# Gate sum by token on TensorE, deeper rings for residuals and fold stores, an extra pair of slots for the second block's x, and bare attention steps ahead of one W1

### What does this kernel compute?

```python
def ffn(x, U, V, W1, b1, W2, b2):
    h = relu(einsum('bsd,de->bse', x, W1) + b1)
    alpha = softmax(einsum('bse,ek->bsk', h, W2) + b2, axis=-1)   # K = 8 gates
    vx = einsum('krd,bsd->bskr', V, x)
    uvx = einsum('kdr,bskr->bskd', U, vx)
    return einsum('bsk,bskd->bsd', alpha, uvx)

def attn(x, Wq, Wk, Wv, q_to_latent, v_up, Wo):
    q_latent = einsum('bthd,hdl->bthl', (x @ Wq.T).reshape(B, T, H, D), q_to_latent)
    latent_k, latent_v = x @ Wk.T, x @ Wv.T
    # causal softmax(q_latent . latent_k), ctx over v_up of latent_v, then Wo
    return ctx.reshape(B, T, H * D) @ Wo.T

x = x + 0.5 * ffn(layernorm(x), U, V, W1, b1, W2, b2)
x = x + attn(layernorm(x), Wq, Wk, Wv, q_to_latent, v_up, Wo)
x = x + 0.5 * ffn(layernorm(x), U, V, W1, b1, W2, b2)
```

### What was edited?

Four parts. (1) Z is summed token-major: for each of the four hb tiles of a Z stage, four matmuls load 128 channels x 128 tokens of hb as weights and stream the 8 gate columns of W2 into 8 columns of ps_z, so ps_z ends with 128 tokens x (4 x 8) gates in place. The copy to zsb and the matmuls of ZT are gone, and W2 is no longer padded; what is left of ZT is VectorE's softmax, which reads ps_z. In phase 1 the order behind W1 becomes V0, Z3, ZT, V1, SP0, V2, SP1, V3. (2) The rings xa (residuals) and fo (fold stores) have four slots in place of three. (3) Pieces 9, 10, 14 and 15 of x (second block) go to the two slots of x1buf that pieces 4 and 5 used, beside the ring xs. (4) A token GAP of cost 16 stands in the fill ahead of the W1 of the second layer's first half, so that the steps there stand without fill.

```diff
--- before.py
+++ after.py
...
-    return ([('V', a, 0, 0)]
-            + [('Z', a, 3, 0), ('V', a, 1, 0), ('ZT', a, 0, 0),
-               ('V', a, 2, 0), ('SP', a, 0, 0), ('SP', a, 1, 0),
-               ('V', a, 3, 0)])
+    return [('V', a, 0, 0), ('Z', a, 3, 0), ('ZT', a, 0, 0), ('V', a, 1, 0),
+            ('SP', a, 0, 0), ('V', a, 2, 0), ('SP', a, 1, 0), ('V', a, 3, 0)]
...
 COST = {'QS': 0, 'QL': 0, 'XH': 0, 'F3': 0, 'SP': 0, 'A': 1, 'Z': 2, 'ZT': 1,
-        'T': 1, 'X3': 0, 'CT': 2, 'QT': 2}
+        'T': 1, 'X3': 0, 'GAP': 16, 'CT': 2, 'QT': 2}
 LAG = 3
...
             spent += COST.get(fill[0][0], 4)
-            o.append(fill.pop(0))
+            if fill[0][0] != 'GAP':
+                o.append(fill[0])
+            fill.pop(0)
     return o + fill + due
...
                  + wo[j + 1][6:])
-    fill += own[3] + x3[3] + w1_parts(8, 0, 8) + wo[4]
+    fill += own[3] + x3[3] + [('GAP', 0, 0, 0)] + w1_parts(8, 0, 8) + wo[4]
     fill += w1_parts(8, 8, 9) + own[4] + w1_parts(8, 9, 16) + v_parts(8)
...
+X1_PIECES = (9, 10, 14, 15)
+N_XS = {n: i for i, n in enumerate(
+    n for n in range(6, 64) if n not in X1_PIECES)}
+XS_LIST = list(N_XS)
 def count_of(*stages):
...
 SIGNALS = ('b1', 'r1', 'lnx', 'st', 'nb1', 'xh', 'w', 'relu', 'z',
-           'zev', 'zt', 'zte', 'sm', 'ez', 'v', 'sp', 'tp', 'st_', 'u', 'kvf',
+           'zte', 'sm', 'ez', 'v', 'sp', 'tp', 'st_', 'u', 'kvf',
            'x1', 'b2', 'fz', 'lnf', 'r2', 'fzv', 'kve', 'kn', 'kt', 'kte',
...
            'w1sv', 'wql', 'one')
-RINGS = {'xsl': 3, 'xsp': 6, 'xal': 3, 'fsl': 3, 'fos': 3, 'w1l': 16,
+RINGS = {'xsl': 3, 'xsp': 6, 'xal': 4, 'fsl': 3, 'fos': 4, 'w1l': 16,
          'x2l': 2, 'wrl': 4, 'yst': 4, 'x2s': 2, 'x2r': 4, 'xnd': 3,
...
         cb = sb('cb_sb', 768)
-        w2p = sb('w2p_sb', 512)
+        w2p = sb('w2p_sb', 128)
         cf = sb('cf_sb', 218, F32)
...
         vupt = sb('vupt_sb', 1024)
-        xa = [sb(f'xa{i}', 512, F32) for i in range(3)]
+        xa = [sb(f'xa{i}', 512, F32) for i in range(4)]
         x1buf = sb('x1buf', 2048, F32)
...
         xn = [sb(f'xn{i}', 1024) for i in range(3)]
-        zsb = sb('zsb', 512, F32)
         hb = [sb(f'hb{i}', 512) for i in range(4)]
...
         mix = sb('mix', 3072)
-        mix2 = sb('mix2', 1536)
+        mix2 = sb('mix2', 2048)
...
         fo = [mix[:, 2048 + 512 * i:2560 + 512 * i] for i in range(2)]
-        fo += [mix2[:, 1024:1536]]
+        fo += [mix2[:, 1024 + 512 * i:1536 + 512 * i] for i in range(2)]
         nmean = a_sb[0][:, 0:128]
...
                 return xs0[n], R['xsp'][n], 16
-            return xs[n % 3], R['xsl'][n % 3], 16 * (n // 3 - 1)
+            if n in X1_PIECES:
+                i = X1_PIECES.index(n)
+                return (xs0[4 + i % 2], R['xsp'][4 + i % 2],
+                        32 + 16 * (i // 2))
+            i = N_XS[n]
+            return xs[i % 3], R['xsl'][i % 3], 16 * (i // 3 + 1)
...
                     if b == 0 and a > 0:
-                        t.wait_ge(S['zev'], a)
+                        t.wait_ge(S['zte'], a)
                     for i in range(4):
                         m = 4 * b + i
-                        mm = t.matmul(ps_z[32 * i:32 * i + 32, :],
-                                      w2p[:, 32 * m:32 * m + 32],
-                                      hb[i][:, :],
-                                      start=(b == 0), stop=(b == 3),
-                                      tile_position=(0, 32 * i),
-                                      skip_group_check=True)
+                        for c in range(4):
+                            mm = t.matmul(ps_z[:, 8 * c:8 * c + 8],
+                                          hb[i][:, 128 * c:128 * c + 128],
+                                          w2p[:, 8 * m:8 * m + 8],
+                                          start=(m == 0 and c == 0),
+                                          stop=(m == 15),
+                                          skip_group_check=True)
                     mm.then_inc(S['z'], 1)
-                elif st == 'ZT':
-                    t.wait_ge(S['zev'], N_ZT[key])
-                    t.wait_ge(*free_of(key))
-                    pz = bank_of(key)
-                    for i in range(4):
-                        mm = t.matmul(pz[:, 8 * i:8 * i + 8],
-                                      zsb[:, 128 * i:128 * i + 128],
-                                      sel8, start=True, stop=True)
-                    mm.then_inc(S['zt'], 1)
                 elif st == 'V':
...
                     v.wait_ge(S['z'], 4 * n)
-                    if n > 1:
-                        v.wait_ge(S['zt'], n - 1)
-                    v.tensor_copy(zsb[:, :], ps_z[:, :]).then_inc(S['zev'], 1)
                     zs3 = zs[:, :].rearrange("p (t k) -> p t k", t=4)
...
                     base = 6 * (n - 1)
-                    v.wait_ge(S['zt'], n)
-                    v.tensor_tensor(zs[:, :], bank_of(key)[:, 0:32], b2r,
+                    v.tensor_tensor(zs[:, :], ps_z[:, 0:32], b2r,
                                     ALU.add).then_inc(S['zte'], 1)
...
                         i = N_XA[key] - 1
-                        v.wait_ge(R['xal'][i % 3], 16 * (i // 3 + 1))
+                        v.wait_ge(R['xal'][i % 4], 16 * (i // 4 + 1))
                         g, nn = b // 4, b % 4
-                        dst = xa[i % 3][:, :]
+                        dst = xa[i % 4][:, :]
                         if g == 3:
                             dst = x1buf[:, 512 * nn:512 * nn + 512]
+                            if nn == 0 and a == 0:
+                                v.wait_ge(S['xh2'], N_XN[('XN', 1, 7)])
                             if nn == 0 and a > 0:
...
                             dst, bank_of(key)[:, :], sg[a % 3][:, g:g + 1],
-                            xa[i % 3][:, :], ALU.mult,
+                            xa[i % 4][:, :], ALU.mult,
                             ALU.add).then_inc(S['x1'], 1)
...
                     v.wait_ge(S['fold'], N_FOLD[tok])
-                    if n >= 3:
-                        v.wait_ge(R['fos'][n % 3], 16 * (n // 3))
-                    v.tensor_copy(fo[n % 3],
+                    if n >= 4:
+                        v.wait_ge(R['fos'][n % 4], 16 * (n // 4))
+                    v.tensor_copy(fo[n % 4],
                                   bank_of(key)[:, :]).then_inc(S['fe'], 1)
...
                                          512 * (b % 4) + 512]
-                y.dma_start(out=xa[i % 3][:, :], in_=src).then_inc(
-                    R['xal'][i % 3], 16)
+                y.dma_start(out=xa[i % 4][:, :], in_=src).then_inc(
+                    R['xal'][i % 4], 16)
...
                     i = N_XN[key]
-                    if n >= 6:
+                    if n >= 4:
                         y.wait_ge(S['xh2'], i)
...
                                 R['xnd'][(i - 1) % 3], 16)
-                    if n >= 6 and n + 3 < 64:
-                        load_xs(n + 3)
+                    if n + 5 in X1_PIECES:
+                        load_xs(n + 5)
+                    if n in N_XS and N_XS[n] + 3 < len(XS_LIST):
+                        load_xs(XS_LIST[N_XS[n] + 3])
                 elif st == 'V' and a == 0 and b == 0:
-                    for i in range(3):
+                    for i in range(4):
                         load_xa(i)
...
                             ).then_inc(S['y9'], 16)
-                    if a < NB and N_XA[key] + 2 < len(XA_LIST):
-                        load_xa(N_XA[key] + 2)
+                    if a < NB and N_XA[key] + 3 < len(XA_LIST):
+                        load_xa(N_XA[key] + 3)
                 elif st == 'FZ':
...
                     y.wait_ge(S['fe'], n)
-                    y.dma_start(out=dst, in_=fo[(n - 1) % 3]).then_inc(
-                        R['fos'][(n - 1) % 3], 16)
+                    y.dma_start(out=dst, in_=fo[(n - 1) % 4]).then_inc(
+                        R['fos'][(n - 1) % 4], 16)
                 elif st == 'W1' and a == 6:
...
                     if b == 0:
-                        for i in range(3):
-                            y.wait_ge(R['fos'][i], 16 * ((66 - i) // 3))
+                        for i in range(4):
+                            y.wait_ge(R['fos'][i], 256)
                         y.wait_ge(S['w1sv'], 256)
...
```

More of the change, by code:

```diff
@@ L312 @@
            'WO': ('x2', N_WO), 'X3': ('x3e', N_X3), 'W1': ('relu', N_W1),
-           'ZT': ('zte', N_ZT), 'T': ('st_', N_T),
+           'T': ('st_', N_T),
            'KM0': ('km2', one(count_of('KM0'))),
@@ L344, in place_banks @@
             name = 'W'
-        elif st in M_STAGES or (st in ('W1', 'ZT', 'T') and a >= 8):
+        elif st in M_STAGES or (st in ('W1', 'T') and a >= 8):
             name = 'M' if i < FIRST_S else 'B' if i < FINAL_S else 'C'
-        elif st in ('KT', 'WU', 'ZT', 'T'):
+        elif st in ('KT', 'WU', 'T'):
             name = 'X'
@@ L386, in build @@
     wkv_in = di('wkv', [128, 16 * 128])
```

(7 more changed lines are left out.)

### What does the profiler show before the change?

One profiled execution on the slowest core, in us unless ns is written; L12 is line 12 of the kernel. 1 busy time (PEld: TensorE's weight loads), 2 busy tenths in 40 slices (PEclk: granted clock), 3 DMA queues, 4 the chain that ended last, 5 costly groups with the idle time before them and its releaser, 6 DMA issues.

```text
span 1431.8 us, 27181 instructions; the slowest of 8 cores (1407.0 to 1431.8 us)
## 1 busy us (share of the span) xinstructions
PE 1329.5 (93%) x9211; PEld 675.8 (47%) x9211; DVE 591.5 (41%) x1111; ACT 538.5 (38%) x997; POOL 90.5 (6%) x119
## 2 busy tenths in 40 slices
PE   3969999989999999997999999899989989999899
PEld 2435545445444444453454444455545545555444
DVE  5122263544645536634524256534633241125304
ACT  3311222231232323222311202576757868777110
POOL 3000100000000100100000001211101010000000
PEclk9988999999999999999999999999989999999999
DMA  9997873995995996989946435113451111228833
GB/s 207 180 184 147 148 198 76 176 228 105 220 204 154 193 179 148 205 178 197 287 131 173 140 86 142 31 60 119 130 151 61 46 60 61 90 46 186 315 118 118
DMA packets 154115, 210.35 MB, mean 147 GB/s; under 512 B 89984, under 2 KB 98560, under 8 KB 150144
## 3 DMA queue, kind: packets, MB, share of 16 engines
q1 hardware_dynamic: 138720, 167.59, 45.4%
q0 software_dynamic: 15264, 41.03, 17.2%
HBM read 174.63 MB, written 46.14 MB: 154 GB/s over the span
## 4 chain that ended last, share of the span: by engine, by line
PE 73%; DMA 14%; DVE 5%; issue 3%; SPq 2%; ACT 2%; DVEq 0%; POOL 0%; ACTq 0%; POOLq 0%
PE ps_w L585 22%; PE ps_m L698 7%; PE ps_m L648 7%; PE ps_w L828 6%; PE ps_m L606 6%; DMA xa<-xt 4%; PE ps_m L886 3%; DMA xsb<-xt 3%; PE ps_m L786 3%; PE ps_m L828 3%; PE ps_x L861 2%; PE ps_kv L861 2%; PE ps_kv L653 2%; DMA w1s<-w 2%; SPq L1436 1%
## 5 line engine op out<-in xcount | busy, mean ns | idle before, releaser
L585 PE MATMUL ps_w<-xh,w1s 128*128 128x512 bf16 x2048 | 466.3, 382 | 0.2 <-DMA w1s<-w 0.2
L585 PEld LDWEIGHTS ps_w<-xh,w1s 128*128 128x128 bf16 x2048 | 195.7, 99 | 233.4 <-issue 15.6
L1250 ACT ACTIVATE hb<-ps_w,cf_sb 128x512 bf16<-128x512 f32 x134 | 91.7, 684 | 397.3 <-PE ps_w L585 278.4
L828 PE MATMUL ps_w<-w1s,kt_sb 65*128 65x512 bf16 x384 | 145.0, 388 | 13.8 <-ACT vupt_sb L1302 5.7
L698 PE MATMUL ps_m<-uw,sT 128*128 128x512 bf16 x600 | 147.5, 380 | 3.8 <-DVE sp L976 2.6
L648 PE MATMUL ps_m<-vw,xh 128*128 128x512 bf16 x512 | 145.5, 386 | 0.1
L1302 ACT ACTIVATE q2l_sb<-ps_w 128x512 bf16<-128x512 f32 x192 | 111.5, 601 | 36.7 <-PE ps_x L861 15.5
L1302 ACT ACTIVATE vupt_sb<-ps_w 128x512 bf16<-128x512 f32 x192 | 111.9, 602 | 32.8 <-PE ps_kv L861 16.8
L1005 DVE SCALAR_TENSOR_TENSOR xa<-ps_m,sg,xa 128x512 f32<-128x512 f32 x96 | 71.6, 746 | 119.5 <-PE ps_m L698 87.5
L653 PE MATMUL ps_kv<-wkv_sb,xh 128*128 128x128 bf16 x512 | 113.4, 221 | 0.0
L606 PE MATMUL ps_m<-xh,w1s 128*128 128x512 bf16 x416 | 104.0, 386 | 8.6 <-DMA xh<-xn 6.6
(11 more groups left out here) (178 smaller groups left out, 1403.1 us busy)
## 6 DMA issues: line engine op xcount, KB each, us to landing
xa<-xt SPq DMA_DIRECT2D x128, 256.0 KB, 5.2
xsb<-xt SPq DMA_DIRECT2D x58, 512.0 KB, 8.1
w1s<-w_d SPq DMA_DIRECT2D x32, 512.0 KB, 3.4
x_d<-x1buf SPq DMA_DIRECT2D x12, 1024.0 KB, 6.6
w1s<-w POOLq DMA_DIRECT2D x16, 512.0 KB, 35.0
mix<-wq POOLq DMA_DIRECT2D x32, 256.0 KB, 7.5
mix<-wop POOLq DMA_DIRECT2D x32, 256.0 KB, 8.3
w_d<-w1s SPq DMA_DIRECT2D x16, 512.0 KB, 7.2
```

What stands on the lines that cost most here:

```text
L585: mm = t.matmul(pw[:, :], w1s[:, 2048 * b + 128 * k:2048 * b + 128 * k + 128], xh[a % 2][:, 512 * k:512 * k + 512], start=(k == 0), stop=( ...
L828: mm = t.matmul(pw[:, :], kt_sb[:, 128 * i:128 * i + 128], qat[j % 2][:, 512 * hg:512 * hg + 512], start=True, stop=not extra)
L1250: s.activation(hb[b % 4][:, :], pw[:, :], AF.Relu, bias=b1[:, b:b + 1]).then_inc(S['relu'], 1)
```

### What were the times without the change?

| what | value |
|---|---|
| time, median of 3 runs | 1441.86 us (1441.59 to 1602.74) |
| the profiled execution: its time / span of its slowest core | 1434.72 us / 1431.8 us (core 3) |
| spans of the eight cores | 1407.0 to 1431.8 us |
| PE busy, PEld busy | 1329.5 us (93%), 675.8 us (47%) |
| DVE busy, ACT busy | 591.5 us (41%), 538.5 us (38%) |
| Z matmuls (L620), 160 | 16.2 us busy |
| ZT matmuls (L632), 80, over both banks | 8.1 + 2.0 us busy |
| PE waiting for zsb ahead of them | 3.1 + 0.8 us |
| DVE copy to zsb, 10 | 6.9 us busy |
| DVE waiting for DMA into xa ahead of L1005 | 31.9 + 14.0 us |
| DVE waiting for DMA out of the fold store buffers ahead of L1089 | 23.2 + 18.8 us |
| DMA share of the first 100 us, in quarters | 0.90, 1.03, 1.01, 1.04 |
| ACT share, 1100 to 1300 us | 0.75 to 0.77 |

### What was predicted before the run?

The prediction took TensorE, busy for 93% of the span, to bound the kernel nearly everywhere. Its terms, 12 - 3 + 8 + 5 + 3 = 25 us off 1441.86, gave 1417 us, with 1404 to 1432 in 8 of 10 cases.

### Did it help?

Run time went down by 1.6%.

The changed kernel takes 1419.42 us at the median of its four runs, 0.984 times the kernel before (95% interval 0.981 to 0.987). In one of the four (1478.16 us) the cores of one die were granted a lower clock (0.92 to 0.93 instead of 0.98); the ratios, and the medians of the experiments, leave such runs out. In a later series the same kernel stood at 0.983 (0.978 to 0.988). The profiled execution took 1418.64 us and the span of its slowest core is 1417.1 us (core 5), against 1434.72 and 1431.8 us.

The account below looks back on a forecast made before the run.

Parts of the forecast that it names:

- the credit of 5 us: Start, second block's x: earlier loads remove part of an 11.2 us wait for xn and 2 us of half clock; 5 us saved.
- both were charged 3 us: Deductions: 2 to 4 us for slower Z groups in the gate, 3 us for TensorE idling in the bare steps.
- Waits that move instead of vanishing: Whole kernel: removed waits reappear elsewhere, leading to 1430 us; called likelier than slow small matmuls, with no chance of its own.
- net 9 us: Gate: about 12 us saved by dropping ZT's visits and the wait for zsb, less 3 us for Z groups.
- The forecast had this: Gate: ZT's ten visits, nearly 0.9 us each, and 3.9 us waiting for zsb go; about 12 us saved.
- took 3 us back: Gate: sixteen matmuls take 0.46 us, 0.05 to 0.1 us more per Z group, 40 times; 2 to 4 us lost.
- 29 ns a matmul: Gate: pace assumed for each small matmul with its own load, from the fold's eight 64-column matmuls in 0.23 us.
- The strongest way to a slower kernel: Gate: 640 small matmuls pace at about 0.1 us, costing 48 us, total 1462 us; slower by over 2% given 0.04.
- The forecast of 8 us: Rings: TensorE stood 6.0 and 5.0 us behind VectorE's residual add; a fourth slot was credited with 8 us.
- the 3 us forecast: Bare steps before second-layer W1: the 6.6 us wait for xh goes, less 3 us of idle time; 3 us won.
- price of 3 us: Bare steps: some 13 run at ScalarE's 0.60 us each, TensorE idle about 0.25 us in each; 3 us lost.

### Why the change gave 1.6%: the gate and the rings carry it, the bare steps add, the second block's pieces do not

The forecast was 25 us off and 1417 us; measured were 1.6% (1.3 to 1.9%), 23 us of 1442, and 1419 us. The step that failed is the credit of 5 us for loading the second block's x earlier: without those loads the kernel takes 0.982 of the time before, no slower than with them (0.984 and 0.983), and with them the first V matmul starts 3 to 5 us later. The gate and the bare steps were under-rated: both were charged 3 us that the traces do not show. That the sum came out close all the same is luck in part: these errors have opposite signs, and a tail (from the last score on) that grew by 2 to 4 us stood in no term. Waits that move instead of vanishing, which the forecast named as the likelier risk, came about at the start: on the slowest core 11.2 us for x went and 22.7 us for weights came.

**The main cause is the gate.** Alone on the kernel before, the new gate sum and its order behind W1 make it 0.990 times as long (0.987 to 0.994), 14 us, or 9 to 19 us by the interval. The forecast's net 9 us is at its edge; it is the trace that shows where the term was off. The trace has the price of it: the float32 transpose of the gate sums held TensorE for 0.86 us ten times (in the third block it starts at 327.75 us and the next matmul at 328.61 us), and TensorE stood a further 3.9 us on the slowest core for the copy ahead of it. That is 12.5 us. The forecast had this, and then took 3 us back for the sixteen small matmuls of a Z group. That step was wrong too: with a W1 tile ahead of it, a group held TensorE from 377.64 to 378.04 us, 0.40 us. The old form, in the kernel before:

```profile
377.74 3.62 PE L585 MATMUL ps_w<-xh,w1s 128*128 128x512 bf16 x16
381.29 0.40 PE L620 MATMUL ps_z<-hb,w2p_sb 128*32 128x512 bf16 x4
```

It held TensorE from the end of its W1 tile at 381.19 us to the next line's start at 381.62 us, 0.43 us, of which 0.10 us was idle (a W1 tile makes way after 3.45 us, and this one started at 377.74 us). Over all cores the medians agree: from the start of the last W1 matmul to the first matmul behind the group it is 0.64 us before and 0.62 us after. Forty groups save about 1 us instead of costing 2 to 4. The forecast took 29 ns a matmul from the fold's 64-column form, where with 8 columns it is 25 ns, and missed the 0.10 us ahead of the old group. The stretch from the first V to the last keys, with eight of the ten blocks in it, is only 7 us shorter with the gate alone, as TensorE's waits behind residual adds and fold casts grow there by 6 us. No run took the new order without the new form.

The strongest way to a slower kernel was that each small matmul would be paced by its weight load's recorded length of about 0.1 us. It would have made a Z group 1.6 us. The 0.40 us rules it out: loads of that recorded length overlap each other. The Trainium skill ("TensorE: Matmul & The Clock Gate", section "Back-to-back issue gap") puts the spacing of matmuls of 1 to 64 columns at about 60 cycles, 25 ns; by that, the trace agrees for 8 columns (25 ns), while the fold's matmuls of 64 columns stood 29 ns apart. The same page of the Trainium skill ("Weight-path perf modes") says that the fast weight load is on for 128 weights that are not float32. The trace fits it as far as it goes: the bf16 loads keep 25 ns, while the eight recorded float32 matmuls of the old transpose took 0.86 us, 108 ns each; no run here shows the load's mode itself.

**The rings.** The forecast of 8 us held in size. Added to the gate, a fourth slot for residuals and for fold stores takes the ratio from 0.990 to 0.985, and with three slots again the full change goes from 0.984 to 0.993: 8 to 13 us. The mechanism is the one argued: with the slots added to the gate VectorE's waits for transfers of residuals and fold stores go from 76 to 40 us, and TensorE, which stood behind it, idles 7 us less in phase 1. What the forecast did not see is that a quicker gate may make the rings worth more: with the gate alone TensorE's waits behind residual adds and fold casts grow from 7 to 13 us. That this is because the same transfers now stand against a quicker TensorE is argued, not shown, as the rings were never deepened under the old gate. Some of the gain comes back elsewhere: TensorE's wait for the gated products ahead of V goes from 2.6 to 4 to 6 us on the mean core.

**The second block's x was the wrong term.** The forecast said that the DMA engines are full for the first 100 us and that earlier loads of x would push W1's later, and still credited 5 us. The push was all there was. The DMA view of the first 125 us gives what the slowest core moved, in the kernel before:

```profile
DMA packets 6149, 23.68 MB, mean 189 GB/s; under 512 B 658, under 2 KB 1042, under 8 KB 5895
...
q0 software_dynamic: 3290, 13.90, 69.5%
q1 hardware_dynamic: 2853, 9.70, 29.7%
```

And in the same stretch after:

```profile
DMA packets 6790, 23.88 MB, mean 191 GB/s; under 512 B 865, under 2 KB 1121, under 8 KB 6615
...
q0 software_dynamic: 3207, 12.50, 64.3%
q1 hardware_dynamic: 3577, 11.30, 35.5%
```

The rate is the same. The queue that GpSimd feeds with the weights (q0) moved 1.4 MB less in that time, and the one with x and the residuals (q1) 1.6 MB more. The wait of 11.2 us for the normalized x ahead of the first V went, and 9.4 us for W1 pieces and 13.3 us for V's weights came. The first V starts at 113 to 115 us instead of 110. Without the extra pieces, and with all the rest of the change, it starts at 109.2 us, the waits for weights are nearly gone, and the kernel takes 0.982 of the time before (0.979 to 0.986), no slower than with them. Two kernels without the bare steps point the same way: 0.990 with the pieces and 0.985 without. The 3 to 5 us at the start are shown; a loss at the end is not, as the intervals with and without the pieces overlap in both pairs.

**The bare steps**, attention steps that run without other work between them, were worth more than the 3 us forecast: the stretch of the scores is 6 to 7 us shorter in each of the four profiles that have them than in the full change without them. In the kernel's time they are less sure: 0.990 without them against 0.984 and 0.983, and 0.985 against 0.982 where the extra pieces of x are out as well, with intervals that overlap. The 6.6 us wait of the second layer's W1 for the transfer of its activations (xh) went, as argued, and the transfer is hidden behind ten more steps. What was mis-sized is their price of 3 us. It was reckoned as idle time of 0.25 us in each of 13 steps at full clock. In the trace TensorE falls to its lower clock after a wait of 1.19 us and then needs 0.65 us for a bare step, no longer in need of waiting for ScalarE, whose exponentials take 0.60 us. The kernel before paid for the lower clock as well, in its W1 work:

```profile
1058.32 1.87 PE L606 MATMUL ps_m<-xh,w1s 128*128 128x512 bf16 x4 [6.63 <-DMA xh<-xn]
1059.98 0.63 PE L828 MATMUL ps_m<-w1s,kt_sb 65*128 65x512 bf16 x1
```

Behind the wait of 6.6 us four W1 matmuls took 1.66 us (1058.32 to 1059.98) instead of 0.86. Over the scores TensorE's busy time is the same before and after (medians of the cores, 146.5 and 248.3 us in the two parts before; 152.9 and 241.7 after), and its idle time falls from 29.8 to 22.3 us. That part of the low clock moved into steps that ScalarE paces is read from the timelines; the first four W1 matmuls still ran at it (1.69 us), and no run varied the clock alone.

**What stays open.** The tail behind the last score is 2 to 4 us longer with the full change (115.1 and 116.9 against 112.7 us), with a wait for W1's reload of 4.5 us on the slowest core where there was 0.9. The full change with three slots has 111.6 us, gate and rings alone 112.1 us, the full change without the extra x pieces 114.0 and without the bare steps 114.7 us; so in these single profiles the longer tail shows only where the fourth slots stand together with one of the other two parts. Its cause stays open. The old gate with rings of four was not tried, so the gate's part is measured only on the kernel before, and neither ring was deepened alone.

### What carries over to other kernels?

Price a small matmul by the distance to its neighbour's start in the timeline, not by its duration or by its load's: here duration 0.17 us, load 0.1 us, real cost 25 ns. That makes it cheap to turn a sum around (data as weights, few columns streamed) wherever the result is wanted with tokens on the partitions, and a copy and a float32 transpose go with it. Where the DMA engines are full, an earlier load gains only what the load that it displaces can spare: look which transfers land just in time before prefetching. Look at a ring's depth again after its consumer has been made faster: here TensorE's waits behind the two rings grew from 7 to 13 us. And judge it on the slowest core, which gained more from it than the median one.

### What did the runs show of the hardware that was not expected?

- Sixteen bf16 matmuls of 128 x 128 weights and 8 columns, each with its own load, held TensorE for 0.40 us, slightly less than four strips of 128 x 32 weights with 512 columns running side by side (0.33 us between starts, and 0.10 us idle ahead of them).
- Among the bare steps TensorE stood for 0.53 and, some 2 us later, 1.19 us; then it ran at its lower clock (512 columns in 0.62 us instead of 0.38) for about 10 us: the granted clock was 0.57 from 1040 to 1052 us, the mean over both levels.
- With the same program on all eight cores, their spans lie 25 us apart (1407.0 to 1431.8 us before), and which core is slowest differs from execution to execution. The slowest is on the mean 15.4 us above the median core in the full change with three slots, 9.5 and 9.7 us with four, and 5.2 us with gate and rings alone.
